# Sparse feed-forward: the order of the gathers, fp16 token parts, and where activations are split

### What is the reference?

```python
xn = layernorm(x).reshape(1792, 256)
logits = xn @ Wr                       # 2nd: after silu(xn @ rw1 + rb1), K = 2
e, weight = top_k(logits, K)           # weight: 1st softmax, 2nd softmax of two, 4th 1
for each token t and each of its K experts e:
    h = act(xn[t] @ W1[e] + b1[e])     # 1st: F 1024, gelu; 2nd: F 512, silu; 3rd here: F 256, gelu
    x[t] += weight * (h @ W2[e] + b2[e])   # 2nd: xn is added too
```

### What was edited?

The routing phase splits the normalised tokens into a high and a low fp16 part and stores both side by side as one row; a gathered row has as many bytes as before. The experts' phase transposes the fp16 parts (four transposes for two) and VectorE copies them out in one operation. GpSimd issues gathers further ahead: up to tile j + XR + 2 before the scatter of tile j. For F under 1024 the activations are split ahead of their transposes, which become fp16 and twice as many, and the weights are split at the end of a step; the bias rows of all experts lie on two partitions, by way of DRAM, and are read as the moving side against a row of ones. The indices of the gathers are made ahead of the list of experts, the function's table is called for early, and the low parts of the first weights move from the routing to the experts' phase.

```diff
+    def bank16(self, name):
+        return self.stack.enter_context(self.nc.psum_tensor(f"{self.tag}_{name}", [128, 1024], F16))
...
+        self.flat = F < 1024
+        self.rows = m.sb("rows", [2, E, F + D] if self.flat else [2 * E, F + D], F16)
+        self.high_rows_in = m.sem("high_rows_in")
...
+    def place_bias(self, sp, biasd):
 
         sp.wait_ge(self.bias_split, 1)
-        sp.dma_start(self.rows[E:2 * E, :], self.low_rows[:, :]).then_inc(self.rows_in, 16)
-
-
-def route_phase(nc, tag, X, XT, ident, iota8, r, w, xnd, Wr, xn, bias=None, rw1=None, rb1=None):
+        if not self.flat:
+            sp.dma_start(self.rows[E:2 * E, :], self.low_rows[:, :]).then_inc(self.rows_in, 16)
+            return
+        for z, rows in enumerate((self.kept_rows, self.low_rows)):
+            sp.dma_start(biasd[z, 0:E * (self.F + D)].rearrange("(e f) -> e f", e=E), rows[:, :]).then_inc(self.high_rows_in, 16)
+        sp.wait_ge(self.high_rows_in, 32)
+        sp.dma_start(self.rows[:, :, :].rearrange("z e f -> z (e f)"), biasd[:, 0:E * (self.F + D)]).then_inc(self.rows_in, 16)
...
+        def low_parts(eng, g):
+            eng.wait_ge(x2_hi, g + 1)
+            return eng.tensor_tensor(x2[:, g * GT:(g + 1) * GT, LO, :], xn[:, g * GT:(g + 1) * GT, :],
+                                     x2[:, g * GT:(g + 1) * GT, HI, :], ALU.subtract)
+
         with nc.Block() as block:
             @block.sync
             def _(sp):
-                sp.dma_start(xnd.rearrange("(b s) d -> s b d", s=S), xn[:, :, :]).then_inc(xn_stored, 16)
-                w.place_bias(sp)
-                sp.wait_ge(xn_stored, 16)
+                for g in range(G):
+                    sp.wait_ge(x2_low[g % 2], g // 2 + 1)
+                    sp.dma_start(xnd.rearrange("(b s) d -> s b d", s=S)[:, g * GT:(g + 1) * GT, :],
+                                 x2[:, g * GT:(g + 1) * GT, :, :].rearrange("s b z d -> s b (z d)")).then_inc(xn_stored, 16)
+                w.place_bias(sp, biasd)
+                sp.wait_ge(xn_stored, 16 * G)
                 sp.wait_ge(w.rows_in, 16)
 
             @block.gpsimd
             def _(pool):
+                for i, g in enumerate((1, 3)):
+                    low_parts(pool, g).then_inc(x2_low[1], 1)
...
                 r.constants(pool)
...
+                for g in range(G):
+                    sp.wait_ge(x2_low[g % 2], g // 2 + 1)
+                    sp.dma_start(xnd.rearrange("(b s) d -> s b d", s=S)[:, g * GT:(g + 1) * GT, :],
+                                 x2[:, g * GT:(g + 1) * GT, :, :].rearrange("s b z d -> s b (z d)")).then_inc(xn_stored, 16)
+                w.place_bias(sp, biasd)
+                sp.wait_ge(xn_stored, 16 * G)
                 sp.wait_ge(w.rows_in, 16)
 
             @block.gpsimd
             def _(pool):
+                for i, g in enumerate((1, 3)):
+                    low_parts(pool, g).then_inc(x2_low[1], 1)
                 r.constants(pool)
 
             @block.tensor
@@ -2052,6 +2085,8 @@
 
             @block.scalar
             def _(act):
+                for g in range(G):
+                    act.copy(x2[:, g * GT:(g + 1) * GT, HI, :], xn[:, g * GT:(g + 1) * GT, :]).then_inc(x2_hi, 1)
...
-                for n in range(w.EARLY // 2):
-                    w.make_low(dve, n)
+                for g in (0, 2):
+                    low_parts(dve, g).then_inc(x2_low[0], 1)
...
+    early = F < 1024
...
-            xs, y = (XT[:, c, 1024:1024 + XR * D].rearrange("p (r d) -> p r d", d=D) for c in (1, 0))
+            xs = XT[:, 1, 1024:1024 + XR * D].bitcast(F16).rearrange("p (r d) -> p r d", d=2 * D)
+            y = XT[:, 0, 1024:1024 + YR * D].rearrange("p (r d) -> p r d", d=D)
         else:
-            xs, y = m.sb("xs", [128, XR, D]), m.sb("y", [128, YR, D])
+            xs, y = m.sb("xs", [128, XR, 2 * D], F16), m.sb("y", [128, YR, D])
+            hk = m.sb("hk", [128, 2, 2, F], F16)
+        ident16, ones16, warm = m.sb("ident16", [128, 128], F16), m.sb("ones16", [2, 128], F16), m.sb("warm", [128, 1])
...
-        xt_bank = m.bank("xt")
+        xt_bank = m.bank16("xt")
         h_bank = [m.bank(f"hb{i}") for i in range(HR)]
-        t_bank = [m.bank(f"t{i}") for i in range(2)]
+        t_bank = [(m.bank16 if early else m.bank)(f"t{i}") for i in range(2)]
...
-                    if j + XR < NT:
-                        gather(j + XR)
+                    for n in range(XR + (j + 2 if j else 0), min(XR + j + 3, NT)):
+                        gather(n)
                     pool.wait_ge(y_done, j + 1)
...
-                        pe.wait_ge(x_low, j)
-                    for c in range(DC):
-                        mm = pe.transpose(xt_bank[:, c * 128:(c + 1) * 128], xs[:, j % XR, c * 128:(c + 1) * 128], ident[:, :])
+                        pe.wait_ge(x_ready, j)
+                    for z in (HI, LO):
+                        for c in range(DC):
+                            at = (z * DC + c) * 128
+                            mm = pe.transpose(xt_bank[:, at:at + 128], xs[:, j % XR, at:at + 128], ident16[:, :])
                     mm.then_inc(turned, 1)
...
+                def add_bias(out, e, cols, **flags):
+                    if w.flat:
+                        pe.matmul(out, ones16[:, :], w.rows[:, bass.ds(e, 1), cols].rearrange("z o f -> z (o f)"), **flags)
+                    else:
+                        pe.matmul(out, r.pick[:, bass.ds(e, 1), :].rearrange("p o t -> p (o t)"), w.rows[:, cols], **flags)
...
-                        pe.matmul(bank[:, 0:BW], r.pick[:, bass.ds(e, 1), :].rearrange("p o t -> p (o t)"), w.rows[:, cols],
-                                  start=True, stop=False)
+                        add_bias(bank[:, 0:BW], e, cols, start=True, stop=False)
...
+                def turn_parts(j):
+                    pe.wait_ge(hk_low, j + 1)
+                    for z in (HI, LO):
+                        if j >= 1:
+                            pe.wait_ge((h_hi, h_low)[z], j)
+                        for f in range(FC):
+                            mm = pe.transpose(t_bank[z][:, f * 128:(f + 1) * 128], hk[:, j % 2, z, f * 128:(f + 1) * 128],
+                                              ident16[:, :])
+                        mm.then_inc(t_done, 1)
...
-                        turn_h(j - 1)
+                        (turn_parts if early else turn_h)(j - 1)
...
-                def high_x(j):
-                    act.wait_ge(turned, j + 1)
-                    if j >= 2:
-                        act.wait_ge(h_done, (j - 1) * NB)
-                    act.copy(x16[:, j % 2, HI, :, :], xt_bank[:, 0:DC * 128].rearrange("p (c t) -> p c t", c=DC)).then_inc(x_hi, 1)
...
+                def high_parts(j):
+                    act.wait_ge(h_made, j + 1)
+                    if j >= 2:
+                        act.wait_ge(t_done, 2 * (j - 1))
+                    act.copy(hk[:, j % 2, HI, :], hs[:, j % 2, :]).then_inc(hk_hi, 1)
+
+                def take_high(j):
+                    act.wait_ge(t_done, 2 * j + 1)
+                    if j >= 2:
+                        act.wait_ge(o_done, j - 1)
+                    act.copy(h16[:, j % 2, HI, :], t_bank[HI][:, 0:F]).then_inc(h_hi, 1)
...
+                act.activation(warm[:, :], ident[:, 0:1], func)
...
+                    if not early:
+                        for n in range(max(w.EARLY, upto(j)), upto(j + 1)):
...
-                def low_x(j):
-                    dve.wait_ge(x_hi, j + 1)
-                    dve.tensor_tensor(x16[:, j % 2, LO, :, :], xt_bank[:, 0:DC * 128].rearrange("p (c t) -> p c t", c=DC),
-                                      x16[:, j % 2, HI, :, :], ALU.subtract).then_inc(x_low, 1)
+                def take_x(j):
+                    dve.wait_ge(turned, j + 1)
+                    if j >= 2:
+                        dve.wait_ge(h_done, (j - 1) * NB)
+                    dve.tensor_copy(x16[:, j % 2, :, :, :].rearrange("p z c t -> p (z c t)"), xt_bank[:, 0:2 * D]).then_inc(x_ready, 1)
+
+                def low_parts(j):
+                    dve.wait_ge(hk_hi, j + 1)
+                    dve.tensor_tensor(hk[:, j % 2, LO, :], hs[:, j % 2, :], hk[:, j % 2, HI, :], ALU.subtract).then_inc(hk_low, 1)
+
+                def take_low(j):
+                    dve.wait_ge(t_done, 2 * j + 2)
+                    if j >= 2:
+                        dve.wait_ge(o_done, j - 1)
+                    dve.tensor_copy(h16[:, j % 2, LO, :], t_bank[LO][:, 0:F]).then_inc(h_low, 1)
...
-                for n in range(w.EARLY // 2, upto(0)):
+                for n in range(upto(0)):
...
-                step(dve.tensor_tensor(passed, r.index[:, :].unsqueeze(2).to_broadcast([S, NT, E]),
-                                       ends.unsqueeze(1).to_broadcast([S, NT, E]), ALU.is_ge))
-                step(dve.tensor_reduce(expert[:, :], passed, AX.X, ALU.add))
-                step(dve.tensor_scalar(expert[:, :], expert[:, :], float(E - 1), None, ALU.min))
```

(103 more changed lines are left out.)

### What did one profiled run look like?

One profiled execution on the slowest core, in us unless ns is written; L12 is line 12 of the kernel. 1 busy time (PEld: TensorE's weight loads), 2 busy tenths in 40 slices (PEclk: granted clock), 3 DMA queues, 4 the chain that ended last, 5 costly groups with the idle time before them and its releaser, 6 DMA issues. The chain is left out here.

```text
span 2812.6 us, 58674 instructions
## 1 busy us (share of the span) xinstructions
PE 2315.3 (82%) x22408; PEld 1495.9 (53%) x22408; DVE 1435.7 (51%) x3378; ACT 1251.1 (44%) x2615; POOL 898.6 (32%) x1028
## 2 busy tenths in 40 slices
PE   4888466665999999996859999999996794799845
PEld 2555222223777777774545666666664352466633
DVE  3666551116555555554674555554554735355463
ACT  2555351114545544542435544544453442356533
POOL 3442111113433344331442323323331552433124
PEclk7899687777999999997879999999998896899968
DMA  5553350003000000001020000000002324433133
GB/s 111 110 104 68 111 178 17 17 15 117 13 13 13 13 7 13 7 2 31 1 86 7 14 8 13 14 8 13 7 1 92 106 66 102 84 75 77 25 107 112
DMA packets 118330, 139.27 MB, mean 50 GB/s; under 512 B 14860, under 2 KB 106956, under 8 KB 118060
## 3 DMA queue, kind: packets, MB, share of 16 engines
q1 hardware_dynamic: 110668, 115.33, 16.1%
q0 software_dynamic: 7392, 20.19, 2.3%
HBM read 93.21 MB, written 17.43 MB: 39 GB/s over the span
## 5 line engine op out<-in xcount | busy, mean ns | idle before, releaser
L846 DVE TENSOR_REDUCE a_mx<-a_pair 112x2 f32<-112x750 f32 x256 | 234.3, 933 | 204.8 <-PE a_pair L915 204.6
L1151 POOL TENSOR_TENSOR a_kp<-a_kp 125x512 f16<-125x512 f32 x192 | 217.4, 1156 | 247.8 <-ACT a_kp L1230 247.8
L298 POOL TENSOR_SCALAR a_P<-a_P,a_inv 112x375 f32<-112x375 f32 x256 | 148.4, 593 | 454.9 <-DVE a_inv L408 454.9
L782 ACT ACTIVATE a_PT<-a_pair 125x672 f32<-125x672 f32 x256 | 186.4, 731 | 104.0 <-PE a_pair L927 102.3
L336 ACT ACTIVATE a_P<-a_masked,a_least 112x375 f32<-112x375 f32 x256 | 153.5, 601 | 100.6 <-DVE a_least L403 100.6
L2224 PE MATMUL f_hb<-w_w1h,f_x 128*128 x588 | 162.5, 423 | 0.0
L403 DVE CUSTOM_DVE_ANT_0 a_masked<-a_s,a_mask_add 112x375 f32<-112x375 f32 x256 | 129.5, 544 | 59.5 <-PE a_s L503 59.5
L470 PE MATMUL a_p<-a_kc,a_wk 128*128 128x375 f16 x768 | 147.1, 328 | 4.9 <-POOL a_kc L292 4.1
L423 DVE SCALAR_TENSOR_TENSOR a_k<-a_p,a_k 128x375 f16<-128x375 f32 x128 | 70.4, 550 | 153.0 <-ACT a_k L347 153.0
L1352 PE MATMUL a_p<-a_kc,a_wk 128*128 128x375 f16 x768 | 141.9, 326 | 5.4 <-POOL a_kc L1143 5.4
L484 PE MATMUL a_p<-a_wv,a_kc 128*125 128x512 f16 x576 | 142.4, 383 | 2.6 <-DVE a_k L423 2.5
(11 more groups left out here) (388 smaller groups left out, 5083.1 us busy)
## 6 DMA issues: line engine op xcount, KB each, us to landing
a_kc<-in_ctxT SPq DMA_DIRECT2D x64, 375.0 KB, 3.6
a_k<-a_k_parts SPq DMA_DIRECT2D x192, 93.8 KB
w_stage<-in_L_ffn_W SPq DMA_DIRECT2D x32, 512.0 KB, 4.9
w_stage<-in_L_ffn_ew SPq DMA_DIRECT2D x16, 512.0 KB, 4.9
w_stage<-expert_rows SPq DMA_DIRECT2D x16, 448.0 KB, 7.1
a_v_in_sb<-in_ctx SPq DMA_DIRECT2D x16, 375.0 KB
a_q<-a_q_parts SPq DMA_DIRECT2D x48, 112.0 KB, 3.6
w_stage<-in_L_ffn_W SPq DMA_DIRECT2D x16, 256.0 KB, 3.6
```

What stands on the lines that cost most here:

```text
L298: pool.tensor_scalar(P[:, p % 4, r, :], P[:, p % 4, r, :], inv[:, p % 4, r:r + 1], 1.0, ALU.mult, ALU.mult).then_inc(P_done, 1)
L782: act.activation(PT[:, p % 4, :, :], pair_bank[slot["turned", p]][0:KP, :, 0:KT * S], ACT.Exp).then_inc(exp_done, 1)
L846: dve.tensor_reduce(mx[:, b % 2, 2 * pair:2 * pair + 2], pair_bank[slot["score", p]][0:S, :, 0:SK], AX.X, ALU.max).then_inc(max_done, 1)
L1151: pool.tensor_tensor(kp16[:, LO, j, hf, r, :, :].rearrange("p c m -> p (c m)"), kp[:, n % 4, :], kp16[:, HI, j, hf, r, :, :].rearrange("p ...
```

### What were the times without the change?

| | before |
|---|---|
| median of three runs | 2825.33 us |
| profiled execution | 2814.51 us, span 2812.6 us |
| TensorE matmul busy | 2315.3 us (82%) |
| VectorE busy | 1435.7 us (51%) |
| ScalarE busy | 1251.1 us (44%) |
| GpSimd busy | 898.6 us (32%) |

### What did the forecast say?

TensorE was taken to bound the F 1024 tiles but to stand still for gathers queued behind scatters. Terms -117 (F 1024), -5 (F 512), -9 (F 256), +9 (routing) gave -122 us, 2703 us, range 2675 to 2738.

### Did it help?

The edit saved 3.1% of the run time.

The changed kernel takes 2735.65 us (2733.04 to 2740.91 in four runs), the kernel before 2826.07 us (2825.02 to 2830.74): a ratio of 0.9686, 95% interval 0.9668 to 0.9704. That is 90.4 us less; 122 us were forecast.

A forecast was written before the change was run, and what follows sets the result against it.

The forecast's parts named there:

- The gather's wait in the F 1024 layer: First feed-forward: TensorE waits 101.7 us before token transposes, gathers being queued behind an older tile's scatter; gathers queued ahead remove it.
- The size of that gain: F 1024 loop: it should end at 527 us where it ended at 644, 117 us less.
- I take 10 us: F 1024 loop: each of the first eight steps, which also split an expert's weights; the last 13 about 7.5 us each.
- The F 512 and F 256 layers: Second and last feed-forward layers: 5 us less in F 512 and some 9 us less in F 256.
- the forecast 5 us: F 512 layer: TensorE is busy for 130.85 of 135 us, so only 5 us less, from transposes and bias rows.
- GpSimd's queue as the bound of F 256: F 256 layer: without gather waits GpSimd's queue (42.45 us busy, 42 operations) bounds it, some 9 us less.
- Routing: Three routing phases: about 3 us longer each, 9 us, from splitting tokens before storing and the bias rows' trip through DRAM.

### Why was the prediction right in its direction and 32 us too low?

The main cause of the gain is the order of the gathers. Put into the old kernel alone, it took it from 2827.11 to 2681.21 us, more than the whole change reached (2735.65). All the rest of the change together costs 54.4 us, and 41.2 us of that is the place of the weight split: with the weights split at the start of a step again, the changed kernel took 2694.45 us. Most of the other 13.2 us lies in the routing phases, which took 8.0 us longer than with the order of the gathers alone.

That 2735.65 us still lies in the forecast range of 2675 to 2738 us is in part luck: the first layer gained 24.5 us more than forecast, and this made up for a part of the 66.5 us by which the two others missed theirs.

- **The gather's wait in the F 1024 layer: right.** The prediction read that TensorE stood still because each gather was queued behind a scatter that waits for an output. The old kernel's timeline shows the queue:

```profile
520.92 0.99 POOL L2192 DMA_INDIRECT expert_rows<-all_XT,f_dest  x1 [13.98 <-DVE all_XT L2365]
522.21 0.97 POOL L2181 DMA_INDIRECT all_XT<-rows,f_src_row  x1 [0.30 <-issue]
524.99 0.29 PEld L2207 LDWEIGHTS f_xt<-all_ident,all_XT 128*128 128x128 f32 x2 [5.50 <-DMA all_XT<-rows,f_src_row]
```

  The gather starts 0.30 us after the scatter's issue has ended, which had waited 13.98 us, and TensorE goes on 2.78 us after the gather's start. Steps of 15.26 us became 7.45 us. (The step of 7.23 us that the prediction set beside them was near the end and had no token transpose left in it.) The prediction also read that the hidden matmuls behind a wait ran at a lower clock (2.55 us instead of 1.47), and that is the rest of the gain: shorter waits of TensorE make 96.7 us of the 141.5, and 42.4 us are its shorter busy time, at a granted clock of 0.97 instead of 0.79. The Trainium skill, page "DMA: Bandwidth & Descriptors", section "Anatomy of one DMA — SWDGE (gpsimd) path", says that a DMA's wait for a semaphore is spent in the sequencer that issues it, and gives about 2.0 us of fixed cost plus the bytes at 436 GB/s, an estimate of 2.3 us for the 128 KB of a gather. The trace agrees with the first: the wait of 13.98 us stands on GpSimd. For the second it shows 2.78 us from the gather's start to the transposes, 0.5 us more than the estimate, and the measured time is the one to go by.
- **The size of that gain: too small.** "I take 10 us" for each of the first eight steps, in which an expert's weights are split, was a term of the sum that was mis-sized. Once the loop runs they take 7.45 us like the later ones: ScalarE and VectorE split the weights beside TensorE's step, not in its path. Eight times 2.55 us makes 20.4 of the 24.5 us by which the loop's 141.5 us less exceeds the 117 forecast.
- **The F 512 and F 256 layers: wrong, and the step that failed.** The prediction gave them 5 and 9 us less and took no account of the place to which the diff moves the weight split. In a step's order of ScalarE and VectorE it now comes behind the half output and its sum, both of which wait for the output at the end of TensorE's step; the next hidden layer waits for it. TensorE stands still 2.6 us in front of the bias row, and at a granted clock of 1.00 a step of F 512 with weights to split takes 6.67 us (2105.96 to 2112.63 and on to 2119.31, from scatter to scatter) instead of 4.13 before. The loops grew by 28.4 and 24.1 us. Moving the split back returned 26.3 and 16.0 us; the late split alone, in the old kernel, cost 20.6 and 18.3 us. The waits have a second price, the clock. In the F 512 loop they make 18.9 us; TensorE was also busy 9.8 us longer, as two more such steps ran in part at the lower clock (their six hidden matmuls took 2.74 us instead of 1.47) and took 9.63 and 8.30 us. The granted clock of that loop was 0.97 before, 0.90 after and 0.96 with the split moved back; in F 256 it was 0.92, 0.71 and 0.85. With the split moved back the F 256 loop is still 8.1 us longer than before; 4.1 of them came with the order of the gathers alone, and the cause of the rest is open.
- **No gain from the fp16 transposes and bias rows in F 512: the forecast 5 us did not come.** Where nothing waits, a step of F 512 takes 4.00 us (2138.00 to 2142.00 between scatters) and took 3.99 before. Two fp16 transposes take as long as the fp32 one they replace: four fp32 activation transposes and eight fp16 ones both hold TensorE about 0.44 us until the next matmul. The bias row of the hidden layer took 0.38 us before and 0.39 after.
- **GpSimd's queue as the bound of F 256: wrong.** With the gather order alone that loop took 71.5 us and before 67.4, though TensorE's gather waits fell from 10.9 to 4.9 us, and GpSimd was busy for 43.08 us of it. TensorE, ScalarE and VectorE pause in it, and in the pause that was followed the others waited for ScalarE; what held ScalarE the profile does not show. These are single profiles, and the reason is open.
- **Routing: right in its sum, its parts not shown.** About 3 us more were forecast for each of the three phases, from the token split and the bias rows' trip through DRAM. From the zeroing of the logits' bank to the first gather they took 4.9 us (F 1024), 1.8 us (F 512) and 3.2 us (F 256) more, 9.9 us in all. The largest is in F 1024, whose bias rows make no such trip, and the 1.8 us are no more than single profiles differ: with the order of the gathers alone, where the routing is the old one, that phase took 1.7 us more than before. The other 5.7 of the 15.6 us outside the loops were not forecast and lie outside these phases; with the order of the gathers alone that part grew by 1.9 us. Neither the 9.9 nor the 5.7 us were taken apart.

The terms: -141.5 + 28.4 + 24.1 + 9.9 + 5.7 = -73.4 us between the profiles, where -117 - 5 - 9 + 9 = -122 was forecast.

### What carries over to other kernels?

In an engine's in-order queue, put what the next step needs ahead of what waits for the end of this one: keeping to this gained 141 us on GpSimd's gathers, and going against it cost 42 us when the weight split was moved behind the half outputs. For each operation that a diff moves, name what the operation ahead of it waits for and who needs its result first. A wait seen in front of an instruction that was rewritten is not that instruction's fault until the old form has been run with the same wait.

### What did the runs show of the hardware?

Pipelined behind each other, an fp16 transpose of 128x128 takes about half of an fp32 one. F 512 before, then after:

```profile
2220.49 0.60 PE L2236 MATMUL f_t<-all_ident,all_XT 128*128 128x128 f32 x4
2220.92 1.03 PE L2248 MATMUL f_o<-w_w2h,f_h 128*128 x4
```

```profile
2126.61 0.61 PE L2282 MATMUL f_t<-f_ident,f_hk 128*128 128x128 f16 x8
...
2127.06 1.03 PE L2306 MATMUL f_o<-w_w2h,f_h 128*128 x4
```

From start to start that is 0.43 us for four fp32 transposes and 0.45 us for eight fp16 ones, about 108 and 56 ns each; the output matmuls behind them take 1.03 us in both, and the granted clock was 1.00 around both (2210 to 2230 us before, 2120 to 2140 us after). Splitting a tile ahead of its transpose therefore moves no time on TensorE.

In F 256 after, short waits cost more than their length. From 2634 to 2667 us, with a wait of 1.44 to 1.78 us in each step, steps took 4.96 to 5.87 us from scatter to scatter, where one without a wait took 2.58 (2675.03 to 2677.61). The granted clock was 0.62; the six hidden matmuls took 1.46 us in most of these steps (2637.08, 2642.86, 2653.30, 2659.17) and 0.83 us in others (2648.22, 2664.84).
